# A four-layer axial transformer kernel: the layer loop written out, tail weights loaded as two halves, another order at the turns between phases

## The chip, the cores and the metric

The kernel runs on one core of a Trainium2 chip. The metric is the device time of one execution in microseconds (us). The kernel before takes 1938.29 us, the median of three runs between 1934.58 and 1941.97.

## The reference

The input `x` has shape (2, 32, 64, 192) in float32: 2 batches, 32 time positions, 64 space positions, 192 channels. It is normalised by GroupNorm with 32 groups, passed through four layers, and the result is added to the input `x`. Each layer is

```
def block(h, p):
    x = _layer_norm(h, lts, ltb)
    h = h + _axial_attn(x, wq_t, wk_t, wv_t, wo_t, bot, 'time')
    x = _layer_norm(h, lss, lsb)
    h = h + _axial_attn(x, wq_s, wk_s, wv_s, wo_s, bos, 'space')
    x = _layer_norm(h, l2s, l2b)
    ff = jax.nn.gelu(x @ w1 + bb1) @ w2 + bb2
    return h + ff
```

Attention has 12 heads of size 16. Time attention runs over the 32 time positions of one space position, space attention over the 64 space positions of one time position. The MLP widens 192 channels to 768 and back.

## The kernel before, in words

The 4096 tokens lie in 32 tiles of 128 rows, which are worked in 16 groups of two tiles (256 tokens). The 192 channels are split into 128 and a tail of 64. The tails of a group's two tiles stand one above the other in 128 partitions, so the tail rows of a weight are held twice, in partitions 0 to 63 and 64 to 127: `wqk_tail`, `wv_tail` and `w1_tail`. `load_split` (L336) loads a weight's first 128 rows with one transfer and fills both copies of the tail with one broadcast transfer; ACT's `load_weights` loads `w1_tail` in the same way (L1172), in two pieces, at steps k=6 and 7, whose transfers are under way in the steps that the trace shows as 7 and 8.

The work is a software pipeline written by hand. `Step(l, k)` says which groups are in which stage in step k of layer l; every engine has a function `step(s)`, a list of `if` lines, and the order of those lines is the order of the work on that engine. A layer has the steps k=4 to 35, and the first layer has five more ahead of them. In a step, `new` is the attention group whose projections to q, k and v are made, `now` the one whose scores are made (one group behind), `old` the one whose weights are turned or applied, `old2` the one behind that. Groups 0 to 15 of a layer are time groups (t0 to t15), 16 to 31 are space groups (s0 to s15), and 32 onward are the next layer's time groups. `proj` is the group whose time out-projection is made, `mlp` the one in the MLP's first half, `down` in its second half, `end` the group that leaves the layer. So a layer has four stages: time steps (k=4 to 15), the first turn from time to space (k=16 to 19), steady steps in which space attention and MLP run together (k=19 to 31), and the closing (k=32 to 35), in which the last MLP groups run beside the next layer's first time groups. The last layer has no next one beside its closing.

`all_layers` (L187) runs the steps of layers 0 to 2 in a loop of the hardware (`eng.Fori`), and the fourth layer is written out behind it. In the loop the layer is a register, so addresses and semaphore values that hang on it are computed by register instructions; in the fourth layer they are constants.

What the steps below touch:
- SP: `set_apart` (L358) writes a time group's attention weights, turned, to the buffer `ptt` with four transfers (L369). `ptt` is one buffer. `stage_time` and `stage_space` (L429, L443) load normalised tokens into `stage` and `ostage`.
- PE (TensorE): `turn_*` transposes normalised tokens through the identity (L501, L503); `qk_main` and `qk_tail` (L556, L562); `v_main` and `v_tail` (L575, L580); scores (L609); `turn_weights` (L631); `weights_v_space` (L645); `weights_v_time` (L664, reads `ptt`); `out_projection` (L672); `mlp_main`, `mlp_tail`, `mlp_down` (L713, L719, L730).
- VectorE (DVE): `residual` (L910), `stats` (L870 to L879), `normalise` (L893), `max_sub` (L926, L937), `sum_inverse` (L945, L951), `normal_space` (L956), `turn_time` (L965).
- ACT (ScalarE): `ln_copy` (L1080) and `ln_copy_time` (L1064), `qk_copy` (L1089 to L1095), `v_copy` (L1106, L1113), `exp` (L1119), `weights_copy` (L1124), `out_copy_time` (L1133, L1137), `out_copy_space` (L1145), `gelu` (L1156). Exp and gelu need different function tables; a table load stands right ahead of the first instruction that needs the other table.
- POOL (GpSimd): `inverse_std` (L1300), `spread_keys` (L1309), `normal_time` (L1315), `mlp_bias` (L1322).

Of the kernel before, what the change touches and what calls it, by code (L numbers as in the profile page):

```python
# [129 lines left out]
class Step:  # L130

    def __init__(self, l, k):
# [15 lines left out]
        self.k = k  # L148
        self.closing = self.mlp and not self.now_s
        self.alone = self.closing and not self.old_s  # L150
        self.ahead = k == GROUPS + 3
        self.v_soon, self.v_late = beside and soon, beside and not soon

# [33 lines left out]
def all_layers(eng, step):  # L187


    for k in range(-1, HEAD):  # L190
        step(Step(0, k))
    with eng.Fori(0, LAYERS - 1) as l:
        layer(eng, l, step)
    layer(eng, LAYERS - 1, step)


def build(nc, x, w, out):
# [4 lines left out]
    with ctx:  # L202
# [54 lines left out]
        mhalf = sb("mhalf", [P, NORM_GROUPS])  # L257
        mask = sb("mask", [P, QUAD])
# [27 lines left out]
        s_centred = sem("groupnorm_centred")  # L286
        s_gnmm = sem("groupnorm_sums")
# [25 lines left out]
        QKV_DMAS = 8  # L313
        WT_DMAS, WB_DMAS, WM_DMAS = QKV_DMAS, QKV_DMAS + 5, 8
# [161 lines left out]
        def _(pe):  # L476
# [257 lines left out]
            def step(s):  # L734
                if s.ahead:
# [5 lines left out]
                if s.old_s and s.mlp and not s.ahead:  # L741
# [12 lines left out]
                if s.old_s and not s.mlp:  # L754

                    weights_v_time(s.old2)
                    turn_weights(s.old, 0, None)
                if s.now_s:
                    scores_space(s.now, 0)
# [13 lines left out]
                if s.mlp:  # L773
                    turn_mlp(s.mlp)
                if s.mlp and s.end:
                    turn_end(s.end, s.new, s.closing)
                if s.closing:
                    if s.old_s:
                        turn_weights(s.old, 1, None)
# [4 lines left out]
                if s.now_s:  # L784
# [29 lines left out]
        def _(dve):  # L814
# [158 lines left out]
            def step(s):  # L973
# [4 lines left out]
                if s.end_row:  # L978
# [3 lines left out]
                    else:  # L982
                        add_input(s.end_row)
                if s.mlp:
                    residual("s", s.mlp)
                    stats("2", s.mlp)
                if s.old_s and s.exp_behind(s.k - 1):
# [6 lines left out]
                if s.old_t and s.now_s:  # L994
                    max_sub(s.now, 0, 1)
# [3 lines left out]
                if s.old_t:  # L999
# [10 lines left out]
                if s.proj and s.now_s:  # L1010
# [3 lines left out]
                if s.now_s:  # L1014
                    sum_inverse(s.now, 0, 1, rs_s[0])
                    normal_space(s.now, 0)
                    if not s.mlp:
# [23 lines left out]
        def _(act):  # L1041
# [119 lines left out]
            def load_weights(s):  # L1161
# [8 lines left out]
                elif c in (6, 7):  # L1170
                    lo = (c - 6) * (FFW // 2)
                    act.dma_start(w1_tail[:, lo:lo + FFW // 2],  # L1172
                                  w["W1"][bass.ds(l, 1), P:D, lo:lo + FFW // 2].to_broadcast([GT, TAIL, FFW // 2]))\
                       .then_inc(s_wm, 16)
# [9 lines left out]

            def step(s):
# [4 lines left out]
                if s.old_s and s.exp_behind(s.k - 1):  # L1190
# [5 lines left out]
                if s.old_s and not s.mlp:  # L1196
# [4 lines left out]
                if s.new and (s.new.apart or s.v_soon):  # L1201
                    v_copy(s.new)
                if s.old_s and not (s.new and s.closing):
# [7 lines left out]
                if s.old2_t and not s.old_s:  # L1211
                    out_copy_time(s.old2)
                if s.now_t:
                    load_weights(s)
# [12 lines left out]
                if s.mlp:  # L1227
                    gelu(s.mlp, s.closing)
                if s.old_s and not s.closing:
# [18 lines left out]
            act.wait_ge(s_b1, 16)  # L1248
            all_layers(act, step)
# [135 lines left out]
```

## Time and profile before

| what | value |
|---|---|
| median of three runs | 1938.29 us (1934.58 to 1941.97) |
| the profiled execution | 1935.2 us |
| its span | 1933.5 us |
| granted TensorE clock, mean over the span | 0.964 of full speed |
| TensorE busy | 1736.9 us (90%) |
| VectorE busy | 1265.1 us (65%) |
| ScalarE busy | 1203.2 us (62%) |
| GpSimd busy | 732.0 us (38%) |

The profile is one execution of the program, taken by the hardware profiler. A row of the timeline gives the start and length of a run of like instructions, the engine, the line, the operation with its output and inputs, how many there were, and in square brackets how long the engine had been idle before them and what ended that wait. A row of the windows gives, for a stretch of the span from A to B, its length and each engine's busy time in it with the number of instructions, then the granted TensorE clock, the busy share of the 16 DMA engines and what they moved in GB/s.

### The profile page before, as it was taken

What the parts mean: (1) busy time and instruction counts of PE and PEld (TensorE: products, weight loads), DVE (VectorE), ACT (ScalarE), POOL (GpSimd) and SP (SyncE); (2) the same over time, 40 slices, a digit from 0 to 9 for tenths busy, and PEclk for the clock granted to TensorE, in tenths of its full rate; (3) what the DMA queues carried; (4) which work ended last, traced back from release to release, by engine and by line L of the source; (5) the groups of instructions that cost most, each with busy time, mean ns of one, the idle gap of its engine ahead of it and who ended that gap; (6) DMA issues with size and microseconds to landing.
All of it is one profiled execution on the core that took longest, in us unless ns stands there. A gap on an engine that the chain in (4) does not pass through costs nothing.

```text
span 1933.5 us, 57783 instructions
## 1 busy us (share of the span) xinstructions
PE 1736.9 (90%) x21952; PEld 1516.9 (78%) x21952; DVE 1265.1 (65%) x2664; ACT 1203.2 (62%) x3076; POOL 732.0 (38%) x1372
## 2 busy tenths in 40 slices
PE   5678899999977889999987789999998898999996
PEld 3567689998866769999876678898987676898986
DVE  4655877777454677777644477777764577767661
ACT  2455567777644567777744456777764565777771
POOL 4555432323235633232334552323233663323220
PEclk9699999999998999999999999999999999999998
DMA  4124200000013310000002330000001343001000
GB/s 94 30 79 116 63 18 13 18 7 9 26 40 99 101 38 18 12 18 2 27 20 61 99 91 21 18 13 13 9 26 26 96 114 94 18 13 38 22 10 17
DMA packets 88187, 79.65 MB, mean 41 GB/s; under 512 B 21336, under 2 KB 79712, under 8 KB 87904
## 3 DMA queue, kind: packets, MB, share of 16 engines
q1 hardware_dynamic: 81032, 69.35, 13.0%
q10 hardware_dynamic: 6872, 6.49, 1.2%
q8 instruction: 182, 2.98, 0.7%
q14 instruction: 101, 0.83, 0.1%
HBM read 18.13 MB, written 3.15 MB: 11 GB/s over the span
## 4 chain that ended last, share of the span: by engine, by line
PE 71%; DVE 8%; DMA 6%; ACT 5%; issue 5%; SPq 4%; POOL 1%; DVEq 0%; ACTq 0%; POOLq 0%
PE ps L730 14%; PE ps L713 9%; PE ps L672 9%; PE ps L556 6%; DMA ptt<-p 5%; PE ps L719 5%; PE ps L609 5%; PE ps L562 4%; PE ps L631 4%; SPq L369 4%; PE ps L664 4%; PE ps L645 3%; PE ps L575 3%; PE ps L501 2%; PE ps L580 1%
## 5 line engine op out<-in xcount | busy, mean ns | idle before, releaser
L1309 POOL TENSOR_SCALAR kbd<-k,mask 128x256 f32<-128x256 f32 (+1 forms) x1024 | 416.5, 428 | 230.8 <-ACT q L1095 230.7
L730 PE MATMUL ps<-w,gt 128*128 128x192 f32 x1536 | 275.6, 338 | 8.8 <-ACT ot_all L1137 6.8
L730 PEld LDWEIGHTS ps<-w,gt 128*128 128x128 f32 x1536 | 257.5, 196 | 14.9 <-issue 7.7
L945 DVE TENSOR_REDUCE sm<-p 128x12 f32<-128x768 f32 (+1 forms) x192 | 182.3, 949 | 123.5 <-ACT p L1119 123.5
L910 DVE TENSOR_TENSOR h<-h,ps 128x384 f32<-128x384 f32 x192 | 105.8, 551 | 231.2 <-PE ps L730 178.3
L926 DVE TENSOR_REDUCE mx<-ps 128x12 f32<-128x768 f32 (+1 forms) x192 | 182.0, 948 | 84.6 <-PE ps L609 79.2
L1300 POOL TENSOR_TENSOR rstd_t<-ve_t,mhalf 128x2 f32<-128x2 f32 x64 | 45.0, 703 | 490.8 <-DVE ve_t L879 490.8
L1119 ACT ACTIVATE p<-p 128x768 f32<-128x768 f32 x192 | 156.4, 839 | 78.6 <-DVE p L937 77.8
L937 DVE TENSOR_TENSOR p<-ps,mx 128x768 f32<-128x768 f32 x192 | 183.9, 958 | 20.5 <-DVE mx L926 1.3
L713 PEld LDWEIGHTS ps<-x,w 128*128 128x128 f32 x1536 | 176.7, 192 | 21.5 <-issue 16.5
L713 PE MATMUL ps<-x,w 128*128 128x128 f32 x1536 | 187.6, 279 | 0.0
L609 PE MATMUL ps<-kbd,q 64*32 64x128 f32 (+1 forms) x4608 | 172.5, 314 | 7.3 <-ACT gt L1156 3.6
L1300 POOL TENSOR_TENSOR rstd<-ve,mhalf 128x2 f32<-128x2 f32 x64 | 45.9, 717 | 312.7 <-DVE ve L879 312.7
L1156 ACT ACTIVATE gt<-ps,b 128x256 f32<-128x256 f32 x384 | 146.9, 481 | 18.3 <-PE ps L719 17.6
L1089 ACT COPY k<-ps 128x256 f32<-128x256 f32 x128 | 47.8, 373 | 166.0 <-PE ps L562 164.9
L664 PE MATMUL ps<-ptt,vt 128*32 128x128 f32 x3072 | 103.9, 287 | 48.3 <-DMA ptt<-p 48.3
L664 PEld LDWEIGHTS ps<-ptt,vt 128*32 128x32 f32 x3072 | 85.1, 114 | 64.1 <-DMA ptt<-p 45.3
L1113 ACT COPY vs<-ps 64x96 f32<-64x96 f32 x512 | 120.2, 235 | 21.0 <-PE ps L580 15.8
L556 PE MATMUL ps<-stage,wqk_t 128*128 128x128 f32 x768 | 113.2, 303 | 16.7 <-DMA stage<-xt_all 8.6
L1156 ACT ACT_TABLE_LOAD x62 | 79.5, 1283 | 77.6 <-PE ps L719 77.6
L609 PEld LDWEIGHTS ps<-kbd,q 64*32 64x32 f32 (+1 forms) x4608 | 89.7, 114 | 48.5 <-issue 32.6
L956 DVE TENSOR_TENSOR p<-p,rs_s 128x768 f32<-128x768 f32 x128 | 122.9, 960 | 4.4
(98 smaller groups left out, 3471.8 us busy)
## 6 DMA issues: line engine op xcount, KB each, us to landing
ptt<-p SPq DMA_DIRECT2D x256, 96.0 KB
ostage<-ot_all SPq DMA_DIRECT2D x64, 256.0 KB, 2.5
stage<-xt_all SPq DMA_DIRECT2D x64, 128.0 KB, 2.0
stage<-xt_all SPq DMA_DIRECT2D x128, 32.0 KB, 1.9
w<-in_L_conv_W ACTq DMA_DIRECT2D x20, 192.0 KB
h<-in_x SPq DMA_DIRECT2D x8, 384.0 KB, 6.0
xt_all<-in_x SPq DMA_DIRECT2D x1, 3072.0 KB, 12.8
out<-h SPq DMA_DIRECT2D x16, 192.0 KB, 2.0
```

The source lines that it names most:

```text
L556: pe.matmul(bank(X0 + t, m * P, (m + 1) * P), wqk[g.kind][:, m * P:(m + 1) * P], source(g)[:, t * P:(t + 1) * P], start=(m == 0), stop=Fal ...
L609: return pe.matmul(o.rearrange("p (h k) -> p h k", h=QUAD), q[rows, col:col + seq], kb[rows, :, col:col + seq], start=True, stop=True)
L664: mm = pe.matmul(o.rearrange("p (s q) -> p s q", s=TSEQ), vt[g.w][:, t, p, e, :], ptt[:, :, at:at + T], start=(e == 0), stop=(e == 1))
L672: mm = pe.matmul(bank(dst, t * D, (t + 1) * D), src[0:rows, c, t * P:(t + 1) * P], wo[kind][0:rows, c, :], start=(c == 0), stop=(c == 1))
L713: pe.matmul(hidden(m, t, closing), w1[:, m * P:(m + 1) * P], x3[:, t * P:(t + 1) * P], start=m in (0, 4), stop=False, skip_group_check=True)
L730: mm = pe.matmul(bank(O0, t * D, (t + 1) * D), gt[g.u][:, m, t * P:(t + 1) * P], w2[:, m, :], start=(m == 0), stop=(m == MT - 1))
L926: dve.tensor_reduce(mx[:, 0:heads], sc, AX.X, ALU.max).then_inc(max_done, inc)
L937: dve.tensor_tensor(pr[g.u][t][:, :].rearrange("p (h k) -> p h k", h=heads), sc, mx[:, 0:heads].rearrange("p (h o) -> p h o", o=1).to_broa ...
L945: dve.tensor_reduce(sm[:, 0:heads], pr[g.u][t][:, :].rearrange("p (h k) -> p h k", h=heads), AX.X, ALU.add).then_inc(sum_done, inc)
L1119: act.activation(pr[g.u][t][:, :], pr[g.u][t][:, :], ACT.Exp).then_inc(exp_done, inc)
L1156: ins = act.activation(gt[g.u][:, m, :].rearrange("p (t n) -> p t n", t=GT), src, ACT.Gelu_apprx_tanh, bias=b1[:, bass.ds(g.l, 1), m:m + 1 ...
L1309: ins = pool.tensor_scalar(kb[:, j, :], k[:, :], mask[:, j:j + 1], 0.0, ALU.mult, ALU.add)
```

## The change

1. The loop over layers 0 to 2 becomes a loop of Python, so all four layers are written out.
2. The broadcast transfer of each tail becomes two transfers of 64 rows, in `load_split` and for `w1_tail`.
3. On PE: at the first turn the second half of s0's scores moves from k=16 to k=17, and at k=19 scores come ahead of the turned weights; in the closing and the opening, the next layer's first `v` come behind the weighted sums; the second `turn_weights` comes ahead of `turn_end`.
4. On VectorE and POOL: at k=16 the residual, statistics and normalising come ahead of the maxima of s0; in the closing `turn_time` and POOL's `normal_time` come ahead of the normalising.
5. On ACT: a new function `table_of` runs a 128x1 activation on a spare tile, which makes the table load stand there: gelu's right behind the exps, exp's behind the copies of `v` at the end of a steady step, and behind `qk_copy` at k=33 and 34. At k=18 `out_copy_space` comes ahead of gelu. In the closing `out_copy_time` comes ahead of `v_copy`.

```
-    with eng.Fori(0, LAYERS - 1) as l:
+    for l in range(LAYERS):
         layer(eng, l, step)
-    layer(eng, LAYERS - 1, step)
...
-            queue.dma_start(tails[:, at:at + hi - lo], w[name][bass.ds(l, 1), P:D, lo:hi].to_broadcast([GT, TAIL, hi - lo]))\
-                 .then_inc(done, 16)
+            for t in range(GT):
+                queue.dma_start(tails[tail(t), at:at + hi - lo], wide(name, l, P, D, lo, hi)).then_inc(done, 16)
...
 # PE, step
-                if s.ahead:
+                if s.first_down:
+                    scores_space(s.now, 0)
                     turn_weights(s.old, 0, None)
...
+                if s.second_s:
+                    scores_space(s.old, 1)
                 if s.proj and not s.mlp:
                     out_projection_time(s.proj)
...
+                if s.v_last:
+                    v_main(s.new, True)
+                    v_tail(s.new)
...
+                if s.closing and s.old_s:
+                    turn_weights(s.old, 1, None)
                 if s.mlp and s.end:
                     turn_end(s.end, s.new, s.closing)
...
 # DVE, step
+                if s.old_t and s.end:
+                    turn_time(s.old)
...
-                if s.old_t and s.now_s:
-                    max_sub(s.now, 0, 1)
...
-                if s.proj and s.now_t:
+                if s.proj and (s.now_t or s.first_s):
                     normalise("s", s.proj)
-                if s.now and not (s.old_t and s.now_s):
+                if s.now:
                     max_sub(s.now, 0, 2 if s.now_t else 1)
...
 # ACT, step
+            def table_of(function, n):
+
+                if n is not None:
+                    act.wait_ge(s_table[function], n + 1)
+                    apart(act)
+                act.activation(spare[function][:, :], mhalf[:, 0:1], functions[function]).then_inc(s_table[function], 1)
...
+                if s.new and s.k in (2 * GROUPS + 1, 2 * GROUPS + 2):
+                    table_of("exp", s.l * GROUPS + s.k - GROUPS - 3)
...
+                if s.v_last and s.old2_t:
+                    out_copy_time(s.old2)
...
                 if s.mlp:
+                    table_of("gelu", s.mlp.N)
+                if s.first_mlp:
+                    out_copy_space(s.old, 1)
+                if s.mlp:
                     gelu(s.mlp, s.closing)
...
+                if s.mlp and s.now_s and s.new:
+                    table_of("exp", s.mlp.N)
...
 # POOL, step
+                if s.old_t and s.end:
+                    normal_time(s.old)
                 if s.end:
                     inverse_std("t", s.end)
```

Three places show what moves. The first is PE at the end of k=18 and the start of k=19: L645 (L649 after) is the weighted sum of space attention, L631 (L635) turns weights, L672 (L676) is the out-projection, L501 (L505) and L503 (L507) turn tokens, L556 (L560) and L562 (L566) are the projections, L609 (L613) are scores. Before:

```order
L645 MATMUL ps<-pts,vs 32x64 x12
L626 ISA
L631 MATMUL ps<-ident,p 128x128 x6
L686 REGISTER_ALU
L672 MATMUL ps<-wo_s,os 128x192 x4
L501 MATMUL ps<-ident,xn_s 128x128 x2
L503 MATMUL ps<-ident,xn_s 128x128
L556 MATMUL ps<-stage,wqk_s 128x128 x6
L562 MATMUL ps<-stage,wqk_tail_s 128x128 x6
L616 REGISTER_ALU
L609 MATMUL ps<-kbd_1,q_1 64x256 x8
```

After:

```order
L649 MATMUL ps<-pts,vs 32x64 x12
L613 MATMUL ps<-kbd_1,q_1 64x256 x8
L635 MATMUL ps<-ident,p 128x128 x6
L676 MATMUL ps<-wo_s,os 128x192 x4
L505 MATMUL ps<-ident,xn_s 128x128 x2
L507 MATMUL ps<-ident,xn_s 128x128
L560 MATMUL ps<-stage,wqk_s 128x128 x6
L566 MATMUL ps<-stage,wqk_tail_s 128x128 x6
```

The scores now stand between the weighted sum and the turned weights, and the register instructions are gone.

The second place is ACT in a steady step: `pts` are the turned weights, `p` the scores, `gt` the MLP's activations, `os` the attention output, `vs` the values. Before:

```order
L1124 COPY pts<-ps 128x768
L1118 REGISTER_ALU
L1119 ACT_TABLE_LOAD
L1119 ACTIVATE p<-p 128x768
L1118 REGISTER_ALU
L1119 ACTIVATE p<-p 128x768
L1156 ACT_TABLE_LOAD
L1156 ACTIVATE gt<-ps,b 128x256 x6
L1145 COPY os<-ps 96x2x128
L1113 COPY vs<-ps 64x6x16 x8
```

After:

```order
L1140 COPY pts<-ps 128x768
L1135 ACTIVATE p<-p 128x768 x2
L1208 ACT_TABLE_LOAD
L1208 ACTIVATE spare_gelu<-mhalf 128x1
L1172 ACTIVATE gt<-ps,b 128x256 x6
L1161 COPY os<-ps 96x2x128
L1129 COPY vs<-ps 64x6x16 x8
L1208 ACT_TABLE_LOAD
L1208 ACTIVATE spare_exp<-mhalf 128x1
```

The exp table's load has gone from ahead of exp to behind the copies of the values, and the gelu table's load no longer stands behind gelu's wait for its input.

The third place is PE at k=34 of the closing: L575 (L579) and L580 (L584) make the next layer's values, L664 (L668) is time attention's weighted sum, L730 (L734) the MLP's second half. Before:

```order
L556 MATMUL ps<-stage,wqk_t 128x128 x6
L562 MATMUL ps<-stage,wqk_tail_t 128x128 x6
L595 REGISTER_ALU
L609 MATMUL ps<-kbd_0,q_0 32x128 x24
L570 REGISTER_ALU
L575 MATMUL ps<-wv_t,stage 128x192 x2
L580 MATMUL ps<-wv_tail_t,stage 128x192 x2
L656 ISA
L664 MATMUL ps<-ptt,vt 32x128 x24
L730 MATMUL ps<-w,gt 128x192 x12
```

After:

```order
L560 MATMUL ps<-stage,wqk_t 128x128 x6
L566 MATMUL ps<-stage,wqk_tail_t 128x128 x6
L613 MATMUL ps<-kbd_0,q_0 32x128 x24
L668 MATMUL ps<-ptt,vt 32x128 x24
L579 MATMUL ps<-wv_t,stage 128x192 x2
L584 MATMUL ps<-wv_tail_t,stage 128x192 x2
L734 MATMUL ps<-w,gt 128x192 x12
```

The weighted sum now stands ahead of the values, so their matmuls lie between it and the MLP's second half.

## Rows read from the trace of the kernel before

**Rows 1.** The page: busy time, share of the span and instructions of each engine.

```profile
PE 1736.9 (90%) x21952; PEld 1516.9 (78%) x21952; DVE 1265.1 (65%) x2664; ACT 1203.2 (62%) x3076; POOL 732.0 (38%) x1372
```

**Rows 2.** Windows: time steps of four layers; first turn, steady steps (layer 2); three closings.

```profile
core 0: us, PE busy (x) PEld busy (x) DVE busy (x) ACT busy (x) POOL busy (x), PEclk, DMA share, GB/s
111.05:189.93 78.88, 64.60 (x1296) 53.89 (x1292) 42.28 (x58) 39.38 (x143) 47.01 (x90) 0.94 0.39 105
572.60:653.56 80.96, 65.51 (x1292) 54.93 (x1292) 40.99 (x56) 38.40 (x139) 44.99 (x87) 0.92 0.38 100
1040.67:1120.77 80.10, 65.03 (x1292) 54.70 (x1293) 41.00 (x56) 38.39 (x139) 44.99 (x87) 0.94 0.38 101
1500.86:1574.60 73.74, 61.58 (x1294) 51.77 (x1292) 42.27 (x58) 40.61 (x145) 46.56 (x89) 0.98 0.40 112
670.73:720.05 49.32, 41.10 (x493) 34.12 (x491) 37.79 (x72) 29.32 (x80) 17.02 (x34) 0.93 0.18 51
720.05:953.70 233.65, 233.52 (x2543) 210.65 (x2543) 173.03 (x412) 175.82 (x404) 73.32 (x141) 1.00 0.05 14
508.47:572.60 64.13, 48.68 (x670) 42.73 (x669) 31.02 (x64) 33.09 (x83) 24.92 (x44) 1.00 0.11 27
972.08:1040.67 68.59, 53.17 (x670) 47.22 (x669) 31.17 (x64) 33.08 (x83) 24.92 (x44) 0.93 0.10 25
1439.27:1500.86 61.59, 49.85 (x671) 44.14 (x669) 29.77 (x62) 30.86 (x78) 23.33 (x43) 0.97 0.09 24
```

**Rows 3.** Timeline, SP's issues of `ptt`: in the loop (layer 2) and in layer 4.

```profile
580.08 3.86 SPq L369 DMA_DIRECT2D ptt<-p  x4
...
1507.73 2.46 SPq L369 DMA_DIRECT2D ptt<-p  x4
```

**Rows 4.** Windows of layer 4's time steps: an ordinary one, then k=7 and k=8.

```profile
1507.61:1514.12 6.51, 5.74 (x130) 4.85 (x129) 3.78 (x5) 3.89 (x14) 5.49 (x12) 1.00 0.45 123
1520.65:1530.16 9.51, 6.15 (x132) 5.03 (x129) 5.54 (x8) 4.99 (x16) 6.50 (x14) 0.94 0.31 84
1530.16:1539.38 9.22, 6.84 (x129) 5.96 (x129) 4.58 (x6) 3.74 (x14) 4.51 (x9) 0.87 0.33 88
```

**Rows 5.** Timeline, PE in layer 4's k=7: the weighted sum that reads `ptt`.

```profile
1527.98 1.82 PE L664 MATMUL ps<-ptt,vt 128*32 128x128 f32 x48 [3.01 <-DMA ptt<-p]
```

**Rows 6.** Timeline, PE at the loop's first turn, from layer 1 to 2.

```profile
572.60 2.29 PE L556 MATMUL ps<-stage,wqk_t 128*128 128x128 f32 x12 [3.72 <-issue]
```

**Rows 7.** Timeline of layer 2's first turn, PE and ACT, k=17 and k=18.

```profile
681.83 0.44 PE L501 MATMUL ps<-ident,xn_s 128*128 128x128 f32 x2 [2.79 <-DVE xn_s L893]
...
712.12 1.28 ACT L1156 ACT_TABLE_LOAD   x1 [0.66 <-PE ps L719]
713.41 2.29 ACT L1156 ACTIVATE gt<-ps,b 128x256 f32<-128x256 f32 x6
...
716.09 0.96 PE L631 MATMUL ps<-ident,p 128*128 128x128 f32 x6 [2.77 <-ACT os L1145]
```

**Rows 8.** Timeline of layer 1's closing, PE and VectorE.

```profile
511.32 0.86 DVE L893 TENSOR_SCALAR xn<-h,mv,rstd 128x128 f32<-128x128 f32 x3 [0.30 <-POOL rstd L1300]
512.82 0.92 PE L575 MATMUL ps<-wv_t,stage 128*128 128x192 f32 x4 [1.11 <-ACT q L1095]
...
530.57 1.54 PE L672 MATMUL ps<-wo_s,os 97*128 97x192 f32 x8 [1.00 <-ACT gt L1156]
...
534.96 2.43 DVE L893 TENSOR_SCALAR xn<-h,mv,rstd 128x128 f32<-128x128 f32 x3 [0.30 <-POOL rstd L1300]
...
537.45 0.44 PE L501 MATMUL ps<-ident,xn 128*128 128x128 f32 x2 [3.10 <-DVE xn L893]
...
550.16 0.93 PE L609 MATMUL ps<-kbd,q 64*32 64x128 f32 x48 [1.21 <-ACT gt L1156]
...
556.64 4.14 PE L730 MATMUL ps<-w,gt 128*128 128x192 f32 x24 [2.26 <-ACT ot_all L1137]
```

**Rows 9.** Timeline, ACT in a steady step of layer 1.

```profile
393.89 0.91 ACT L1080 ACTIVATE stage<-ps,gains 128x256 f32<-128x256 f32 x2 [1.48 <-PE ps L503]
```

More of the change, by code:

```diff
@@ L257, in build @@
         mhalf = sb("mhalf", [P, NORM_GROUPS])
+        spare = {f: sb(f"spare_{f}", [P, 1]) for f in ("exp", "gelu")}
         mask = sb("mask", [P, QUAD])
@@ L286, in build @@
         s_centred = sem("groupnorm_centred")
+        s_table = {f: sem(f"{f}_table_wanted") for f in ("exp", "gelu")}
         s_gnmm = sem("groupnorm_sums")
@@ L740, in step @@
                     turn_space(s.prev_proj)
-                if s.old_s and s.mlp and not s.ahead:
+                if s.old_s and s.mlp and not s.first_down:
                     turn_weights(s.old, 0, s.end_row)
@@ L783, in step @@
                     turn_weights(s.old, 1, None)
-                if s.now_s:
+                if s.now_s and not s.first_s:
                     scores_space(s.now, 1)
@@ L998, in step @@
                     stats("s", s.proj)
-                if s.old_t:
+                if s.second_s:
+                    sum_inverse(s.old, 1, 1, rs_s[1])
+                    normal_space(s.old, 1)
+                if s.old_t and not s.end:
                     turn_time(s.old)
-                if s.proj and s.now_t:
+                if s.proj and (s.now_t or s.first_s):
                     normalise("s", s.proj)
-                if s.now and not (s.old_t and s.now_s):
+                if s.now:
                     max_sub(s.now, 0, 2 if s.now_t else 1)
@@ L1009, in step @@
                     max_sub(s.now, 1, 1)
-                if s.proj and s.now_s:
+                if s.proj and s.now_s and not s.first_s:
                     normalise("s", s.proj)
@@ L1016, in step @@
                     normal_space(s.now, 0)
-                    if not s.mlp:
+                    if s.second_s:
                         max_sub(s.now, 1, 1)
@@ L1171, in load_weights @@
                     lo = (c - 6) * (FFW // 2)
-                    act.dma_start(w1_tail[:, lo:lo + FFW // 2],
-                                  w["W1"][bass.ds(l, 1), P:D, lo:lo + FFW // 2].to_broadcast([GT, TAIL, FFW // 2]))\
-                       .then_inc(s_wm, 16)
+                    for t in range(GT):
+                        act.dma_start(w1_tail[tail(t), lo:lo + FFW // 2], wide("W1", l, P, D, lo, lo + FFW // 2))\
+                           .then_inc(s_wm, 16)
                 elif c in (8, 9, 10):
@@ L1183, in load_weights @@
                     act.dma_start(b2[:, :], w["b2"][bass.ds(l, 1), :].to_broadcast([P, D])).then_inc(s_wm, 16)
+            functions = {"exp": ACT.Exp, "gelu": ACT.Gelu_apprx_tanh}
+            def table_of(function, n):
[3 more added lines that the diff above has]
+                act.activation(spare[function][:, :], mhalf[:, 0:1], functions[function]).then_inc(s_table[function], 1)
             def step(s):
@@ L1195, in step @@
                     qk_copy(s.new)
-                if s.old_s and not s.mlp:
+                if s.new and s.k in (2 * GROUPS + 1, 2 * GROUPS + 2):
+                    table_of("exp", s.l * GROUPS + s.k - GROUPS - 3)
+                if s.second_s:
+                    exp(s.old, 1, 1)
                     out_copy_time(s.old2)
@@ L1210, in step @@
                     exp(s.now, 0, 2)
-                if s.old2_t and not s.old_s:
+                if s.old2_t and not s.old_s and not s.v_last:
                     out_copy_time(s.old2)
-                if s.now_t:
-                    load_weights(s)
                 if s.old_s and s.closing:
@@ L1227, in step @@
                 if s.mlp:
+                    table_of("gelu", s.mlp.N)
+                if s.first_mlp:
+                    out_copy_space(s.old, 1)
+                if s.mlp:
                     gelu(s.mlp, s.closing)
-                if s.old_s and not s.closing:
+                if s.old_s and not s.closing and not s.first_mlp:
                     out_copy_space(s.old, 1)
@@ L1248, in _ @@
             act.wait_ge(s_b1, 16)
+            for function in ("gelu", "exp"):
+                table_of(function, None)
             all_layers(act, step)
@@ L1337, in step @@
                     inverse_std("2", s.mlp)
-                if s.old_t:
+                if s.old_t and not s.end:
                     normal_time(s.old)
```

28 lines of the change are left out of this document (17 added, 11 removed).

## The prediction, made before the changed kernel ran

> **What bounds the kernel now.** The page first: TensorE is busy 1736.9 of the 1933.5 us of the span, the next engine 1265.1 [rows 1]. Nothing is gained except where TensorE waits or runs at a lower clock, so I cut the program into stages and read busy time and granted clock of each [rows 2]. The steady steps have no slack to give: in layer 2's twelve (k=19..30) TensorE is busy 233.52 of 233.65 us, at clock 1.00. The waits lie elsewhere: about 14 us in each layer's time steps (78.88 us, busy 64.60, in layer 1; 12.16 even in layer 4), 8.22 in the first turn, and 15.45, 15.42 and 11.74 in the three closings. For each of these I then read the timeline: which wait ends last.
>
> **Time steps, k=4..13.** Layer 4 is already written out without a loop and takes 73.74 us; the three layers of the loop take 78.88, 80.96 and 80.10 [rows 2]. The reason shows at SP: the four transposing transfers `ptt<-p` of a group take 3.86 us to issue in the loop, 2.46 in layer 4 [rows 3], and TensorE waits for them each step. Once every layer has addresses that are constants, I give all of them layer 4's pace: 5.1 + 7.2 + 6.4 = **18.7 us**.
>
> Layer 4 itself stumbles twice, at k=7 and k=8: 9.51 and 9.22 us against 6.51 for an ordinary step. In both, `w1_tail` is on its way; PE waits 3.01 us for `ptt`, and while it waits the DMA engines are less busy than in the ordinary step (0.31 and 0.33 against 0.45) [rows 4, 5]. So few engines seem to carry the broadcast transfer and the `ptt` pieces queue behind it. With two plain transfers of 64 rows I let both steps fall to 6.5: 9.51 + 9.22 - 13.0 = 5.7 us a layer, **22.8 us** in four. Bounds: 0 (the same bytes queue for the same engines) to 5.7; I take the top, because the DMA engines as a whole have room. The split also adds eight issues a layer on SP (`load_split`, twice four matrices) and two on ACT. One issue of a `ptt` piece takes 2.46 / 4 = 0.6 us in layer 4 [rows 3]; taken at that, SP's eight cost nothing where they stand behind a step's `ptt`, and 4 x 8 x 0.6 = 20 us if each delayed one. SP waits for other engines between groups, so I take 0 and keep 20 for the upper end.
>
> The Trainium skill, page "DMA: Bandwidth & Descriptors", section Rules for kernel authors, speaks for both ends: a leading zero-stride broadcast of c copies confines a transfer to at most c engines, while two transfers to disjoint partition halves serialize and are not worth it. By the second the term is 0, which is a rival below. The trace's low DMA share beside a waiting PE agrees with the first.
>
> **The loop's turn.** PE waits 3.72 us for nothing but its own issue at the first matmul of layer 2 [rows 6], once more in layer 3 at the like place; these are counted within the closings.
>
> **First turn, k=16..19.** 49.32 us, busy 41.10 [rows 2]. At k=17 PE waits 2.79 us for `xn_s`, which VectorE normalises only after the maxima of s0 [rows 7]. The change puts the normalising first, and the scores that those maxima read later; I leave 0.4 and gain 2.4. At the end of k=18 PE waits 2.77 us for `os`, copied by ACT behind a table load of 1.28 and a gelu of 2.29 [rows 7]; the change copies first and gives PE scores to do meanwhile. The gelu's own end is late next, so I leave 1.0 and gain 1.8. Together 4.2 a layer, **16.8 us**. Bounds: 0, when VectorE, busy 37.79 of 49.32, only passes the wait on to the scores; 8.2 a layer, when all idle goes.
>
> **Closing, k=32..35.** Layer 1's 15.45 us of idle are ten waits. I take: the two for q copies (1.11 each; one stands [rows 8]) wholly, as `v` comes after the weighted sums; the two behind gelu, 1.00 and 1.21 [rows 8], by 2.1 together, since the table is there sooner; 1.65 of the 3.10 for `xn`, whose normalising takes 2.43 us beside POOL's product where one step earlier, without it, it took 0.86; that product is moved ahead [rows 8]; all 2.26 for `ot_all`, as `out_copy_time` goes ahead of `v_copy` [rows 8]; the loop's 3.72 [rows 6]; 0.2 of the rest. That is 12.15 and leaves 3.3: a closing of 48.7 + 3.3 = 52.0. Layers 2 and 3 have the same work, and some of it at half clock (0.93 and 0.97 over the stretch); with no waits to lose the clock in, they go to 52.0 too: 12.1 + 16.6 + 9.6 = **38.3 us**. Bounds: the loop's two turns alone, 7.4, to 48.
>
> **Edits at nothing.** In the steady steps the exp table's load moves from ahead of exp (1.28 us, as any [rows 7]) to the end of the step. Next there is `ln_copy`, ahead of which ACT now idles 1.48 us [rows 9], so the move costs nothing; without that cover, up to 1.3 a step, 48 steps, 62 us. The gelu table's early load has the wait for the first MLP matmuls as cover. At k=19 `weights_copy` follows the early load; what shows of its 1.28 there is inside the 1.0 I left. Opening and layer 4's closing: 0; the two loads before the first layer fall into ACT's wait for the first projections.
>
> A table load takes 1.28 us and the gelu follows it at once [rows 7]. The Trainium skill, page "ScalarE: Activation LUTs", section What ACT_TABLE_LOAD costs, gives 1283 ns and some 1380 ns of drain, 2.66 us a switch. By the page, an estimate of 1.38 more at the seven places where an early load has no cover would make the sum 9.7 us smaller. The row has no such gap, so the drain is not charged.
>
> **Sum.** 18.7 + 22.8 + 16.8 + 38.3 = 96.6 us. The sum is made against the profiled execution, 1935.2 us (span 1933.5): 1838.6. The median of the runs shown, 1938.3, stands 3.1 above that execution, and I add most of it: **1841 us**.
>
> **Rivals.**
> 1. *The reordering only moves the waits.* At the turn VectorE's chain of residual, statistics, normalising and maxima, and in the closing the chain PE, VectorE, POOL, VectorE, PE, are of fixed length. For it: VectorE is busy 0.77 of the turn. Against it: the named waits end on engines that were doing something else first, a gelu or a product. Turn 0 and closing 7.4: gain 48.9, **1889**; half of it, 1865.
> 2. *Split transfers queue as the broadcast did.* For it: the bytes are the same, and the `ptt` pieces are behind them still. Against it: the low DMA share [rows 4]. 22.8 back: **1864**.
> 3. *Written-out layers keep the loop's pace* (the change does not do what it says), because SP's 3.86 us are not the loop's registers. 18.7 back: **1860**. Against it: layer 4 is the same code with constants, and is quicker in every ordinary step.
> 4. *Slower: the instructions run late.* The place is TensorE's instruction stream over layers 1 to 3, which now passes once through fresh code. The price is a stall like the loop's, 3.72 us [rows 6]; 96.6 / 3.72 = 26 more of them and nothing is gained, with one in every second step, 64 in all, 238 us are lost and the time is about **2079**. Against it: layer 4 is fresh code already, and its time steps are the quickest. The Trainium skill, page "Runtime: NRT & Kernel Launch", section Instruction fetch mechanics, says that code is fetched ahead in sequence and that a taken branch outside the window stalls. Both the 3.72 us and layer 4 agree.
>
> **How the numbers follow.** Forecast 0.60; rival 1 in whole or half 0.18; rival 2 0.11; rival 3 0.08; rival 4 0.03. The forecast's own range is 1818 (turn and closings lose nearly all their idle, 16 + 7 us more) to 1861 (the issues' 20). The range goes on to 1875 and takes in rivals 2, 3 and half of 1. Left out: rival 1 in whole, two of these together, rival 4, below 1818; some 0.2. A measurement of this kernel can tell about 0.5%, 9.7 us, from no change: faster 0.95, within it 0.02 (rival 4 with some 25 stalls, or rivals 1 to 3 together), slower 0.03.
>
> **What would show it.** Time steps of 68 us in each layer, and k=7, 8 at 6.5. `ptt` issues of 2.5 us in each layer; if 3.9, rival 3. If PE still waits 3 us for `ptt` at k=7 with `w1_tail` in flight, rival 2. A turn of 45.1 us for k=16..18 and its end, `xn_s` no longer the releaser at k=17. Closings of 52 us, no wait for `ot_all`, and no "issue" of 3.7 us. Steady steps of layer 2 at 233.6 for twelve; a wait of PE for `pts` there means that the table load lacks its cover. The forecast is wrong if the steady steps move at all, or if "issue" grows.

## The result, and the profile after

The changed kernel takes 1846.6 us (median of four runs, 1841.65 to 1849.25) against 1936.43 before: ratio 0.9532, 95% interval 0.9498 to 0.9566. The forecast was 1841. The profiled execution of the changed kernel took 1849.25 us, 86.0 less than that of before. Its page gives TensorE's busy time, 24 us less than in [rows 1], though it does the same 21952 matmuls:

```profile
PE 1712.7 (93%) x21952; PEld 1495.0 (81%) x21952; DVE 1256.3 (68%) x2664; ACT 1233.6 (67%) x3205; POOL 731.9 (40%) x1372
```

The windows of the changed kernel, cut at the same steps as [rows 2]: time steps of four layers, first turn and twelve steady steps of layer 2, three closings. The columns are those of [rows 2].

```profile
114.35:184.08 69.73, 60.23 (x1291) 50.54 (x1292) 41.92 (x58) 38.89 (x140) 47.03 (x90) 1.00 0.44 116
550.50:619.62 69.12, 60.33 (x1291) 50.53 (x1292) 41.89 (x58) 39.56 (x141) 47.06 (x90) 1.00 0.44 117
986.63:1056.21 69.58, 60.01 (x1291) 50.43 (x1292) 42.02 (x58) 39.91 (x142) 47.05 (x90) 1.00 0.43 116
1423.41:1492.52 69.11, 60.36 (x1291) 50.56 (x1292) 41.89 (x58) 39.55 (x141) 47.01 (x90) 1.00 0.44 117
636.78:681.15 44.37, 39.37 (x508) 31.68 (x507) 37.45 (x72) 29.64 (x82) 16.98 (x34) 1.00 0.20 57
681.15:914.52 233.37, 232.42 (x2528) 210.24 (x2527) 173.54 (x412) 183.08 (x430) 73.33 (x141) 1.00 0.05 14
496.95:550.50 53.55, 49.65 (x670) 44.15 (x669) 26.73 (x62) 31.00 (x84) 22.86 (x42) 0.97 0.12 31
932.79:986.63 53.84, 49.93 (x670) 44.43 (x669) 26.73 (x62) 31.02 (x84) 22.87 (x42) 0.97 0.12 31
1369.58:1423.41 53.83, 49.93 (x670) 44.43 (x669) 26.73 (x62) 31.01 (x84) 22.86 (x42) 0.97 0.12 31
```

The windows show where the time went, stage by stage. The sums over the layers (the turns of the other layers are taken from the same view):

| stage | before | after | gained | forecast |
|---|---|---|---|---|
| time steps k=4..13, four layers | 313.7 | 277.5 | 36.1 | 41.5 |
| first turn k=16..18 and its end, four layers | 195.7 | 177.4 | 18.3 | 16.8 |
| closings, three | 194.3 | 161.2 | 33.1 | 38.3 |
| opening, steady steps, end | | | -1.6 | 0 |
| profiled execution | 1935.2 | 1849.25 | 86.0 | 96.6 |

Two things in these rows are not in the sum of the forecast. In the time steps and the turn, TensorE's granted clock is 1.00 where it was 0.92 to 0.98: its busy time fell there by some 4.4 us in layer 1 (64.60 to 60.23) and 1.7 in layer 2's turn (41.10 to 39.37), for nearly as many matmuls in the first (1296 and 1291) and more in the second (493 and 508). A shorter wait paid twice. And the opening is 3.3 us longer up to layer 1's k=4, though the change touches it little; of the kernels below whose opening is the same, two begin k=4 at 111.6 and 114.6 us, so that lies within the spread of single executions.

At the turn the wait for `xn_s` is down from 2.79 to 0.66 us and the end of k=18 waits 0.92 for gelu in place of 2.77 for `os` (PE's timeline of layer 2, against [rows 7]):

```profile
645.16 0.44 PE L505 MATMUL ps<-ident,xn_s 128*128 128x128 f32 x2 [0.66 <-DVE xn_s L904]
...
679.33 1.54 PE L676 MATMUL ps<-wo_s,os 97*128 97x192 f32 x8 [0.92 <-ACT gt L1172]
```

In the closing the waits for `ot_all`, gelu and the loop are gone or small, but one stayed. The timeline of layer 1's closing, POOL, VectorE and PE, against [rows 8]:

```profile
520.58 3.22 POOL L1347 TENSOR_SCALAR kbd<-k,mask 128x256 f32<-128x256 f32 x8
520.62 1.45 DVE L904 TENSOR_SCALAR xn<-h,mv,rstd 128x128 f32<-128x128 f32 x3 [0.30 <-POOL rstd L1338]
...
522.13 0.69 PE L505 MATMUL ps<-ident,xn 128*128 128x128 f32 x2 [2.12 <-DVE xn L904]
...
523.68 4.74 PE L734 MATMUL ps<-w,gt 128*128 128x192 f32 x24
...
539.17 4.14 PE L734 MATMUL ps<-w,gt 128*128 128x192 f32 x24 [0.45 <-ACT ot_all L1153]
```

POOL's product is out of the way, but its next work, the spread keys, now runs beside the normalising: 1.45 us, where [rows 8] have 2.43 (beside the product until 536.36, then beside the spread keys) and 0.86 with POOL idle. PE waits 2.12 us, and the 24 matmuls behind it take 4.74 us where they take 4.14 at k=34: the granted clock is 0.85 from 523.4 to 529.0, so for a part of them it is at the lower of its two levels.

In the time steps of layers 2 to 4 PE now waits for the tokens (4.3 to 8.7 us a layer) and hardly for `ptt` (at most 1.9, where it was 9.4 to 13.3); in layer 1 it still waits 5.6 us for `ptt`. The timeline around layer 2's k=7 (DMA issues of ACT and SP, and PE):

```profile
568.91 0.48 ACTq L1189 DMA_DIRECT2D w_tail<-in_L_conv_W  x1
569.44 0.61 ACTq L1189 DMA_DIRECT2D w_tail<-in_L_conv_W  x1
570.13 2.46 SPq L373 DMA_DIRECT2D ptt<-p  x4
...
577.63 1.58 PE L560 MATMUL ps<-stage,wqk_t 128*128 128x128 f32 x12 [1.79 <-DMA stage<-xt_all]
```

`w_tail` is issued ahead of all four `ptt` pieces. In the kernel before it went out among them, ahead of the wait of [rows 5]:

```profile
1520.82 2.45 SPq L369 DMA_DIRECT2D ptt<-p  x4
...
1522.29 0.57 ACTq L1172 DMA_DIRECT2D w_tail<-in_L_conv_W  x1
```

The new place comes from a line of the change that neither its description nor the prediction names: on ACT `load_weights` moved ahead of `exp` and `out_copy_time`.

### The profile page after: what moved, and what is told of

It is laid out like the page before. It is cut to its first block and busy times, and to the rows that moved or that the text cites. A ratio compares the mean times of both kernels' runs of the same rounds, so it can differ in the third digit from the quotient of the medians.

```text
span 1847.5 us, 56084 instructions
## 1 busy us (share of the span) xinstructions
PE 1712.7 (93%) x21952; PEld 1495.0 (81%) x21952; DVE 1256.3 (68%) x2664; ACT 1233.6 (67%) x3205; POOL 731.9 (40%) x1372
## 5 line engine op out<-in xcount | busy, mean ns | idle before, releaser
L734 PE MATMUL ps<-w,gt 128*128 128x192 f32 x1536 | 275.5, 338 | 3.4 <-ACT gt L1172 2.0
L734 PEld LDWEIGHTS ps<-w,gt 128*128 128x128 f32 x1536 | 257.5, 196 | 9.6 <-issue 2.3
L1135 ACT ACTIVATE p<-p 128x768 f32<-128x768 f32 x192 | 162.0, 846 | 133.8 <-DVE p L948 132.6
L613 PE MATMUL ps<-kbd,q 64*32 64x128 f32 (+1 forms) x4608 | 172.5, 314 | 4.7 <-DVE p L948 4.0
L1353 POOL TENSOR_TENSOR p<-p,rs_t 128x768 f32<-128x768 f32 x64 | 94.8, 1481 | 122.6 <-DVE rs_t L962 122.6
L560 PE MATMUL ps<-stage,wqk_t 128*128 128x128 f32 x768 | 105.9, 291 | 30.4 <-DMA stage<-xt_all 24.7
L560 PEld LDWEIGHTS ps<-stage,wqk_t 128*128 128x128 f32 x768 | 96.6, 202 | 40.9 <-issue 40.2
L613 PEld LDWEIGHTS ps<-kbd,q 64*32 64x32 f32 (+1 forms) x4608 | 90.0, 114 | 45.4 <-issue 29.0
L1140 ACT COPY pts<-ps 128x768 f32<-128x768 f32 x128 | 102.1, 797 | 33.6 <-PE ps L635 32.5
```

Of the source, the lines that this page charges most:

```text
L560: pe.matmul(bank(X0 + t, m * P, (m + 1) * P), wqk[g.kind][:, m * P:(m + 1) * P], source(g)[:, t * P:(t + 1) * P], start=(m == 0), stop=Fal ...
L613: return pe.matmul(o.rearrange("p (h k) -> p h k", h=QUAD), q[rows, col:col + seq], kb[rows, :, col:col + seq], start=True, stop=True)
L734: mm = pe.matmul(bank(O0, t * D, (t + 1) * D), gt[g.u][:, m, t * P:(t + 1) * P], w2[:, m, :], start=(m == 0), stop=(m == MT - 1))
L1135: act.activation(pr[g.u][t][:, :], pr[g.u][t][:, :], ACT.Exp).then_inc(exp_done, inc)
```

## The experiments

Medians are of 4 to 10 runs, beside the kernel before on the same chip (1935.4 to 1936.2). "Time steps" is the sum of the four windows k=4..13, read as above.

**The layers written out, alone.** The kernel before with one edit:

```
-    with eng.Fori(0, LAYERS - 1) as l:
+    for l in range(LAYERS):
         layer(eng, l, step)
-    layer(eng, LAYERS - 1, step)
```

> The kernel before with all four layers written out, nothing else. My theory: the loop's registers slow SP's issues (3.86 us for four transfers, 2.46 without) and the loop's turn costs 3.7 us twice. So the time steps k=4..13 of layers 1 to 3 fall to layer 4's 73.7 us (18.7 us in all), the two turns of the loop go (7.4 us), the ptt issues are 2.5 us in every layer: 1936 - 26 = 1910 us. Rival, only the two turns cost anything: 1929. Rival, late instructions: 1936 or slower, with issue waits spread over the layers.

Measured: 1926.9 us, ratio 0.9965 (0.994 to 0.9989). Time steps 313.2 us, as before (313.7). The closings fell from 194.3 to 187.8: the loop's two turns gave 8.0 us (k=35: 11.55 and 11.52 to 7.54), and 1.5 were lost elsewhere, in layer 1 at a lower clock. The window of layer 4's time steps, and the timeline of layer 2 (SP) and of layer 4's k=7 (PE):

```profile
1492.27:1568.37 76.10, 62.78 (x1293) 52.78 (x1292) 42.23 (x58) 40.62 (x144) 46.74 (x89) 0.96 0.39 108
```

```profile
580.97 2.45 SPq L368 DMA_DIRECT2D ptt<-p  x4
...
1521.14 2.79 PE L663 MATMUL ps<-ptt,vt 128*32 128x128 f32 x48 [4.03 <-DMA ptt<-p]
```

SP issues in 2.45 us in layer 2 as well, as expected, but PE waits for `ptt` as long as before: 47.1 us over the whole run, 48.3 before. Layer 4's 73.74 us in [rows 2] was no pace of constants: the same layer takes 76.1 here, and layer 1, now without the loop, 81.3 where it took 78.9. Layers 2 and 3 are 2.0 and 3.2 us shorter; that is one execution, and the medians, 8.5 us apart, leave little beside the two turns.

What sets the pace instead is VectorE. From one turning of the weights (L965) to the next it goes through maxima, subtraction, ACT's exp, sum, reciprocal and POOL's product, one behind the other. Two ordinary steps of the loop in the kernel before (layer 2), VectorE's timeline:

```profile
598.67 0.98 DVE L965 STREAM_TRANSPOSE p<-p 128x768 f32<-128x768 f32 x1 [1.70 <-POOL p L1315]
...
605.63 0.98 DVE L965 STREAM_TRANSPOSE p<-p 128x768 f32<-128x768 f32 x1 [1.69 <-POOL p L1315]
```

That is 6.96 us. In most ordinary steps of layer 4 of the same run, and of all layers written out, it is 6.86 or 6.87. So the loop costs some 0.1 us a step, by estimate 2 to 3 us in its three layers, not 18.7. Around k=7 and k=8 of the kernels with the broadcast at its old place it is 8 to 12 us, since PE comes late with the scores (in layer 2 VectorE waits 4.31 us for them).

**The split, alone.** The kernel before with two transfers of 64 rows in `load_split` and for `w1_tail`:

```
-            queue.dma_start(tails[:, at:at + hi - lo], w[name][bass.ds(l, 1), P:D, lo:hi].to_broadcast([GT, TAIL, hi - lo]))\
-                 .then_inc(done, 16)
+            for t in range(GT):
+                queue.dma_start(tails[tail(t), at:at + hi - lo], wide(name, l, P, D, lo, hi)).then_inc(done, 16)
```

> The kernel before with the tail weights loaded as two transfers of 64 rows, nothing else. My theory: k=7 and k=8 fall from 10.0 to 11.2 us to an ordinary step of the loop, about 7.2, and to 6.5 in layer 4: 3 x 7.2 + 5.7 = 27 us less at most, 1910; at least 15 us less, 1921. Rival, the halves queue as the broadcast did: no change, 1936, k=7 and k=8 still at 10 to 11.

Measured: 1910.6 us, ratio 0.9882 (0.9838 to 0.9926). Time steps 283.8, all four layers between 70.2 and 71.5, with the loop; k=7 and k=8 at 6.3 to 7.0. The timeline of layer 2's k=7 and k=8 (PE, SP, ACT):

```profile
593.84 1.52 PE L664 MATMUL ps<-ptt,vt 128*32 128x128 f32 x48 [1.13 <-DMA ptt<-p]
595.47 2.65 SPq L369 DMA_DIRECT2D ptt<-p  x4
596.43 0.48 ACTq L1173 DMA_DIRECT2D w_tail<-in_L_conv_W  x1
597.00 0.57 ACTq L1173 DMA_DIRECT2D w_tail<-in_L_conv_W  x1
...
600.17 1.52 PE L664 MATMUL ps<-ptt,vt 128*32 128x128 f32 x48 [0.57 <-DMA ptt<-p]
```

The halves are issued among the `ptt` pieces, just where the broadcast was, and PE waits 1.13 and 0.57 us for `ptt`; at these two steps of the four layers it is 0.3 to 1.1 us, against 2.4 to 4.3 in the kernel before. The DMA engines show what differs. Their busy share in slices of a quarter of a microsecond, in tenths: the kernel before from 1520 to 1530 us, and this one from 592 to 602:

```profile
DMA  3000000097591883933923415111111111131000
...
DMA  6955691502300000203928877969729442050000
```

In the first, PE's wait of [rows 5] ends at 1527.98, and from 1526.25 to 1528.75 the share is 0.1: two or three of sixteen engines, by estimate, are still at work. In the second no such tail stands behind the halves. That the last `ptt` pieces stood behind the broadcast on these few engines is inferred from this, not seen. The rule that two halves serialize and are not worth it (the Trainium skill, page "DMA: Bandwidth & Descriptors", section Rules for kernel authors) sets them against one transfer over 128 partitions; here they stand in place of a broadcast, and the measured ratio decides for them. The other rule of that section, that a leading broadcast of c copies confines a transfer to at most c engines (here c = 2), agrees with the tail of 0.1.

**The broadcast back in the changed kernel.** The edit above reversed, in the changed kernel.

> The changed kernel with the broadcast transfers back. My theory: k=7 and k=8 cost 5.7 us more in each layer, 1846.6 + 22.8 = 1869 us, and nothing else in the profile moves. Rival, the split gave nothing and the time steps got quicker by other means: 1847.

Measured: 1851.3 us; time steps 280.0. Neither value was met: the split is worth 5 us here, not 23. The timeline of layer 1's k=7 and k=8 (ACT, SP, PE) shows what differs:

```profile
128.41 1.12 ACTq L1188 DMA_DIRECT2D w_tail<-in_L_conv_W  x1
129.63 3.09 SPq L373 DMA_DIRECT2D ptt<-p  x4
...
137.07 2.79 PE L668 MATMUL ps<-ptt,vt 128*32 128x128 f32 x48 [2.94 <-DMA ptt<-p]
...
145.00 1.52 PE L668 MATMUL ps<-ptt,vt 128*32 128x128 f32 x48 [0.88 <-DMA ptt<-p]
```

The second broadcast goes out at 134.47, behind one group's pieces and 5.5 us ahead of the next's (139.96): PE waits 0.88 us for `ptt`. The first is 1.2 us ahead of its group's pieces and costs 2.94. So the moved `load_weights` cures a part of what the split cures. The next two kernels fill the square.

**`load_weights` at its old place**, with the split (first) and with the broadcast (second):

```
-                if s.now_t:
-                    load_weights(s)
                 if s.old_s and not (s.new and s.closing):
                     out_copy_space(s.old, 0)
...
+                if s.now_t:
+                    load_weights(s)
                 if s.old_s and s.closing:
                     out_copy_space(s.old, 1)
```

> The changed kernel with ACT's load_weights back behind exp and out_copy_time, the tails still split. New theory: what costs at k=7 and k=8 is the broadcast w1_tail issued among the four ptt pieces; splitting it or issuing it sooner each cure most of it. Then the time steps stay at 277 to 284 us in all four layers: 1847 to 1853 us. Rival, the sooner issue alone is what brought the time steps down and the split is idle: 310 us, 1880.

> The changed kernel with the broadcasts back and ACT's load_weights back behind exp and out_copy_time. New theory: both cures gone, so k=7 and k=8 are at 10 to 11 us again in every layer and the time steps at about 313 us (313.7 before, 313.2 with the layers written out alone) against 277.5: 1846.6 + 36 = 1882 us. Rival, each cure is worth its own few us (4.7 for the broadcast): 1855.

Measured: 1848.6 and 1872.0 us.

| time steps, four layers (median of the kernel) | loads sooner | loads at the old place |
|---|---|---|
| split | 277.5 (1846.6) | 280.4 (1848.6) |
| broadcast | 280.0 (1851.3) | 302.8 (1872.0) |

Either cure alone does nearly all, and the second adds little, since VectorE's 6.87 us a step are then the pace; without both, k=7 and k=8 are at 9.2 to 10.8 us again and 25 us are lost. That is less than the 36 expected: 302.8 is still 10 us under the 313.2 of the written-out layers alone, and which of the other edits gives these 10 was not told apart.

**`w1_tail` alone split**, the tails of q, k and v as broadcasts in the changed kernel.

> The changed kernel with the broadcast back for the tails of q, k and v, and w1_tail alone split. My theory: the whole gain of the split is in k=7 and k=8, since the other tails are loaded in steady steps in which TensorE waits for nothing: 1846.6, no change within 5 us. Rival, half the gain of the split is in q, k and v: 1858.

Measured: 1843.3 us, time steps 276.3: no change. The tails of q, k and v, loaded in steady steps from the second layer on, gave nothing.

**The old closing**, on PE, VectorE and POOL, in the changed kernel:

```
-        self.v_last = self.v_soon and self.new_t and self.new.c < 5 and (self.old_s or self.old2_t)
+        self.v_last = False
...
-                if s.old_t and s.end:
-                    turn_time(s.old)
...
-                if s.old_t and s.end:
-                    normal_time(s.old)
```

(and `turn_weights` behind `turn_end` again).

> The changed kernel with the closing's order of before on PE, VectorE and POOL (values ahead of the weighted sums, turn_time and normal_time behind the normalising, turn_end ahead of the turned weights); the early table loads stay. My theory: each of the three closings goes from 53.7 us to about 59: the waits for the q copies (1.1 twice), for ot_all (2.3) and 1 us of that for xn come back: 1846.6 + 16 = 1863 us. Rival, the written-out layers and the early tables gave the closing's gain, and the order nothing: 1847.

Measured: 1863.9 us. In its trace each closing takes 57.1 us, 3.3 more than after, and two of the waits of [rows 8] are back (window and PE's timeline of layer 1's closing):

```profile
493.02:550.09 57.07, 48.43 (x671) 42.79 (x670) 29.77 (x62) 30.50 (x81) 23.38 (x43) 1.00 0.10 26
```

```profile
520.83 0.44 PE L505 MATMUL ps<-ident,xn 128*128 128x128 f32 x2 [3.10 <-DVE xn L903]
...
538.14 4.14 PE L734 MATMUL ps<-w,gt 128*128 128x192 f32 x24 [1.07 <-ACT ot_all L1150]
```

The wait for `ot_all` is 1.07, not 2.26: the early exp table stays, and its load of 1.28 us no longer stands ahead of the copy. The three closings lose 10 us in this trace; it belongs to the fastest of five executions (1853.8), and where the other four lost 10 to 15 us more (1863.4 to 1868.4) no trace shows. The clock hides a part: this closing runs at 1.00, the changed one mostly at 0.97. Where a kernel with the new closing happens to keep its clock, as the one with `w1_tail` alone split in layer 1, it takes 52.16:

```profile
497.53:549.69 52.16, 48.25 (x671) 42.76 (x669) 26.75 (x62) 31.01 (x84) 22.88 (x42) 1.00 0.12 32
```

So the order is worth 4.9 us a closing at the same clock; 52.16 is close to the 52.0 of the forecast.

**The old turn**, k=16 to 19 on PE, VectorE and ACT, in the changed kernel; the core of it:

```
-                if s.first_down:
-                    scores_space(s.now, 0)
-                    turn_weights(s.old, 0, None)
+                if s.first_down:
+                    turn_weights(s.old, 0, None)
...
-                if s.first_mlp:
-                    out_copy_space(s.old, 1)
...
-                if s.now:
+                if s.now and not (s.old_t and s.now_s):
                     max_sub(s.now, 0, 2 if s.now_t else 1)
```

> The changed kernel with the first turn's order of before on PE, VectorE and ACT (k=16 to 19); the early table loads stay. My theory: k=16 to 18 goes from 44.4 back to about 49 us, the wait for xn_s of 2.8 at k=17 and that for os of some 2.8 at the end of k=18: 1846.6 + 4 x 4.5 = 1865 us. Rival, the turn's chain is of fixed length and the tables or the unrolled code shortened it: 1847 to 1852.

Measured: 1860.6 us, the four turns 194.4 us (after: 177.4, before: 195.7). Both waits are back in layer 2 (PE's timeline):

```profile
652.79 0.44 PE L505 MATMUL ps<-ident,xn_s 128*128 128x128 f32 x2 [2.81 <-DVE xn_s L900]
...
687.88 0.85 PE L635 MATMUL ps<-ident,p 128*128 128x128 f32 x6 [2.35 <-ACT os L1154]
```

Without the new order 17.0 of the turn's 18.3 us are lost, though the early tables stay.

**No early table loads**: the calls of `table_of` taken out of the changed kernel.

> The changed kernel without the early table loads (the loads stand ahead of the first exp and the first gelu again), order of all else as in the changed kernel. My theory: steady steps as before (233.4 us for twelve), since both loads were hidden there; the closings lose 1.0 to 1.3 us at two places each, 2.2 x 3 = 6.6, the turn about 1 a layer: 1846.6 + 10 = 1857 us. Rival, the early loads are what made the reordering work, and most of the 51 us of turn and closing hang on them: 1875 or more. Rival, an early load costs as much as it gives: 1847.

Measured: 1863.3 us. Steady steps unchanged, as expected; the closings 166.4 (5.1 more), the turns 187.7 (10.3 more, where 4 were expected). So order and tables both are needed at the turn. PE's timeline, layer 1's closing and the end of layer 2's turn:

```profile
516.29 1.54 PE L676 MATMUL ps<-wo_s,os 97*128 97x192 f32 x8 [1.00 <-ACT gt L1172]
...
684.05 1.22 PE L676 MATMUL ps<-wo_s,os 97*128 97x192 f32 x6 [2.35 <-ACT gt L1172]
```

The wait for gelu at the end of k=18 is 2.35 us, against 0.92: the table's 1.28 us and a little. The longest of the four turns, layer 4's 48.61 us, is also at clock 0.93.

**Tokens one step sooner.** What PE waits for in the time steps of layers 2 to 4 is mostly `stage`, which SP issues behind `ptt`. In the changed kernel:

```
-        ... for d in (2, 1, 0, -1, -2))
+        ... for d in (3, 1, 0, -1, -2))
...
+                apart_now = s.new and s.new.apart
+                if s.next and s.next.kind == "t" and apart_now:
+                    stage_time(s.next)
                 if s.coming:
                     stage_space(s.coming)
                 if s.old_t:
                     set_apart(sp, s.old, range(TSEQ))
+                if s.next and s.next.kind == "t" and not apart_now:
+                    stage_time(s.next)
```

> The changed kernel with SP loading a time group's tokens one step sooner, in the steps k=4 to 12 ahead of the four ptt transfers instead of behind them. In the changed kernel every second of these steps PE waits 1.7 to 2.7 us for stage, which SP issues behind ptt. My theory: SP's issues are what bounds the time steps now, so the stage waits go and a step falls from 6.7 to about 5.9: 7 us a layer, 1846.6 - 28 = 1819 us. Rival, the DMA engines are the bound (busy 0.44, with the weights in flight): the wait goes over to ptt, 1840 to 1850. Rival, slower: SP now waits for the values ahead of ptt and ptt comes later, 1855.

**The MLP's weights behind the time steps**: W1, `w1_tail`, W2 and b2 loaded at k=13 to 16 instead of k=4 to 12 (`wo_s` stays at k=11), first alone, then with the tokens one step sooner.

> The changed kernel with the loads of W1, w1_tail, W2 and b2 moved from the steps k=4 to 12 to k=13 to 16, where the time steps' transfers are over. Theory: these loads on the same DMA engines are what is left of the waits for ptt and stage (PE idles some 9 us of 69 in each layer's time steps); then a step falls from 6.7 to about 6.0: 6 us a layer, 1846.6 - 24 = 1823 us, and the turn does not get longer. Rival, the waits are latency of issue and landing, whatever else is in flight: 1847. Rival, slower: the loads now collide with the loads of attention output at k=13 to 16: 1855.

> The same with SP loading the tokens one step sooner as well. Theory: with the weights out of the way the order on SP is what is left, the waits for stage go and only the chain of ptt (some 4.3 us from the weighted sum to the next) is left: a step of 5.8 to 5.9, 1846.6 - 30 = 1817 us. Rival, ptt takes the wait over as it did without the move: as the kernel with the loads moved alone.

Measured: 1842.9, 1845.4 and 1847.0 us; time steps 277.0, 276.0 and 275.6. None is faster than the changed kernel beyond the spread of its own runs. The two theories, SP's order and the weights in flight, fall. With the tokens sooner the wait goes over to `ptt`, as the rival said. In the last kernel the steps settle at 6.87 us (layer 2, k=10 to 12; timeline of PE, VectorE and SP):

```profile
600.42 1.52 PE L672 MATMUL ps<-ptt,vt 128*32 128x128 f32 x48 [0.69 <-DMA ptt<-p]
...
602.05 0.98 DVE L980 STREAM_TRANSPOSE p<-p 128x768 f32<-128x768 f32 x1 [1.60 <-POOL p L1356]
602.96 0.92 DVE L941 TENSOR_REDUCE mx<-ps 128x24 f32<-128x768 f32 x1
603.15 2.45 SPq L373 DMA_DIRECT2D ptt<-p  x4
...
603.98 0.96 DVE L952 TENSOR_TENSOR p<-ps,mx 128x768 f32<-128x768 f32 x1
...
605.98 0.95 DVE L960 TENSOR_REDUCE sm<-p 128x24 f32<-128x768 f32 x1 [1.04 <-ACT p L1139]
...
607.02 0.30 DVE L966 RECIPROCAL rs_t<-sm 128x24 f32<-128x24 f32 x1
607.30 1.52 PE L672 MATMUL ps<-ptt,vt 128*32 128x128 f32 x48 [0.71 <-DMA ptt<-p]
...
608.92 0.98 DVE L980 STREAM_TRANSPOSE p<-p 128x768 f32<-128x768 f32 x1 [1.60 <-POOL p L1356]
```

SP issues `ptt` at 603.15, right behind the end of the turning (603.03) and 1.2 us behind the last weighted sum (601.94): it waits for VectorE, not for the buffer. From one turning to the next it is 6.87 us, and in that round VectorE waits only for ACT's exp (1.04) and POOL's product (1.60). The changed kernel and the two others have the same round in nearly all their ordinary steps, so neither SP's order nor the weights could shorten them. What a shorter round would give was not tried.

## Why the prediction was right, and where a step of it failed

- **Bound.** Right: the steady steps moved by 0.3 us in twelve, and the gain of 86.0 us is where TensorE waited or ran at a lower clock: its busy time fell by 24.2, its idle time by 61.8.
- **Time steps, "I give all of them layer 4's pace": 18.7 us.** This step failed. Written out alone, the time steps stayed at 313 us. SP's slow issues were the loop's, and went with it, but VectorE's round of 6.87 us, 6.96 in the loop, sets the pace of ordinary steps, which the prediction left out. Layer 4's quicker time in one execution was taken for a pace; 2.5 to 3.0 us of each layer's 5.1 to 7.2 lay in k=7 and k=8, where the broadcast is. Rival 3 had the outcome right and its reason wrong: the 3.86 us were the loop's registers. VectorE's round also sets the floor that the sum did not know: 69.1 to 69.7 us a layer, where 68 was forecast.
- **The split, 22.8 us.** Right in mechanism, sized too low alone: 29.9 us of trace (313.7 to 283.8) with the loop, of the medians 24.8. That it makes up for part of the failed term, so that the sum for the time steps is only 5.4 us off, is luck. It takes in more than k=7 and 8: the clock in the time steps rose from 0.92 to 0.98 up to 0.98 to 1.00. In the changed kernel it shares its gain with the sooner `load_weights`, which the prediction had not seen.
- **First turn, 16.8 us.** 18.3, by two parts of which one was forecast: in layer 2 the idle time fell by 3.2 us (8.22 to 5.00), where 4.2 were to go, and 1.7 more is clock.
- **Closing, 38.3 us.** 33.1. The loop's part came as said (8.0 at k=35 for 7.4), and so, nearly, did the table's, `ot_all`'s (0.45 is left) and the q copies' (0.37 is left in layer 1). The term for `xn` was mis-sized: 1.65 of its 3.10 us was to go, 0.98 did, since POOL's spread keys took the product's place beside the normalising. Waits are 1.8 of the 5.2 us that are missing; the other 3.4 are busy time, since the clock was lower in each of the three closings: 52.16 where it stays up, 53.6 to 53.8 here.
- **Edits at nothing.** Right for the steady steps. The early tables, priced at 2.1 us a closing and at nothing of their own in the turn, are worth 1.7 a closing and 10.3 in the four turns.
- **The table's price.** Where the gelu table's load of 1.28 us stands in front of gelu again, the wait at the end of k=18 grows by 1.43 us (0.92 to 2.35). The Trainium skill's drain of some 1.38 us a switch (page "ScalarE: Activation LUTs", section What ACT_TABLE_LOAD costs) shows in no row here.
- **Rivals 1, 2 and 4.** The old turn and the old closing cost 14 and 17 us, so the waits were not only moved; the split alone gains 25; in the changed kernel no `issue` wait as long as the loop's stands at the layers' turns (PE waits 0.27 us for `vt` at layer 2's k=4; the longest `issue` wait before the same matmuls is 1.5).

## What to carry to other kernels

Find which transfer stands among the pieces that an engine waits for, and change its shape or its moment; here either alone gave 20 to 25 us. Don't take one stage of one execution for a pace: compare the same stage in several layers and runs before a term rests on it, and look for a round of work on any engine that takes just as long as the step; once it is the pace, a cure elsewhere adds nothing. When work that disturbs an operation is moved away, look which work of that engine comes next beside it.

## What the runs showed that was not expected

- Two copies of 64 rows disturb other transfers far less than one broadcast of the same bytes, at the same place in the order: a wait for `ptt` of 0.3 to 1.1 us against 2.4 to 4.3.
- The same closing, in the same order, takes 52.16 or some 53.84 us from layer to layer and run to run, with the clock over it at 1.00 or 0.97; which one comes was not to be told from the order of the work. The old closing's wait of 3.10 us at the same place left the clock at 1.00, the new one's 2.12 mostly did not. In the kernel with `w1_tail` alone split, PE waits 2.12 us for `xn` in layers 1 and 2 alike, and the 24 matmuls behind take 4.07 us in the one and 5.75 in the other, so the length of the wait does not decide it:

```profile
522.71 0.44 PE L505 MATMUL ps<-ident,xn 128*128 128x128 f32 x2 [2.12 <-DVE xn L904]
...
523.53 4.07 PE L734 MATMUL ps<-w,gt 128*128 128x192 f32 x24
...
957.42 0.44 PE L505 MATMUL ps<-ident,xn 128*128 128x128 f32 x2 [2.12 <-DVE xn L904]
...
958.24 5.75 PE L734 MATMUL ps<-w,gt 128*128 128x192 f32 x24
```
